# Attention pass: VectorE multiplies the messages of all 16 pieces, and ScalarE's row fetches double in number and in density

## The chip, the cores and the metric

One Trainium2 chip, one core. The number that counts is the device time in microseconds of that core, from the first to the last instruction. The kernel before takes 4334.12 us (median of 3 runs, 4333.52 to 4335.44).

## The reference

Two graph layers over N = 12500 nodes and 212500 edges sorted by destination. The change touches the second alone, a graph attention with 4 heads of 32 channels:

```python
xt = (x @ W.T + bias).reshape(n, H, C)
alpha = leaky_relu(alpha_src[row] + alpha_dst[col], 0.2)
amax = jax.ops.segment_max(alpha, col, num_segments=n)
ex = jnp.exp(alpha - amax[col])
denom = jax.ops.segment_sum(ex, col, num_segments=n)
msg = xt[row] * (ex / (denom[col] + 1e-16))[..., None]
out = jax.ops.segment_sum(msg, col, num_segments=n)
```

For each edge a row of `xt` (128 values and 4 source scores, 528 bytes) is fetched by its source node, weighted by its exponential, and summed over the edges of its destination.

## The kernel before, in words

The edges stand in 104 groups of 2048, 16 pieces of 128 edges each (an edge a partition). The first phase gathers rows of `rel_table` (512 bytes) group by group and adds them up; the second, the attention pass, gathers rows of `xt_table` into `G[:, slot, piece, :]`, four slots in a ring. One group (the last) goes through a short loop ahead of the others (`listed`); the other 103 (`MAIN`) are unrolled, one round each. In the round of group gr:

- **GpSimd** (POOL) gathers, one indirect DMA a piece (`gather`, L650), for a group later on. It needs the group's indices (`idx_ready`), and the messages of the group four back finished (`msg_ready`, `tail_ready`).
- **Piece 15 of some groups** comes without GpSimd: for groups with g % 8 in (2, 5, 7) SyncE fetches its 128 rows with 128 small DMAs (L542, `fetch_rows`), into one of three buffers; for the groups of `ACTED` ScalarE does the same (L823, `act_rows`), into one of two. `ACT_STEP[1]` is the step between such groups, `ACT_LEAD[1]` how many rounds before its own the fetch of a group begins, `ACT_EACH[1]` how many rows go out behind each round (index 1 is the attention pass, index 0 the first phase). Ahead of every 16 rows ScalarE loads their 16 addresses into registers (L480, in the helper `load_places`, from a line that L805 brings). ScalarE copies a fetched piece into `G` (`move_side`, L989) two rounds before the group's own.
- **VectorE** (DVE), in this order: `nodes(gr)` (the maximum over TensorE's result, L1518, up to L1521, which sets `node_ready`); in every fourth round `finish` for four blocks of nodes (up to L1643); `scores(gr+1)`, which waits for the next group's gathers (L1502, L1504); `edges(gr)`, which waits for `node_ps` (L1537 to L1544, which sets `z_ready`); `merge(gr-1)` (L1565, L1568); the picks (L1548); the messages M = G * w (L1554) in three instructions by `SLICES`; `prepare(gr+2)` (up to L1491).
- **ScalarE** (ACT), in `att_scalar`: turns the mask into `hit` (L941, an alias in `w_all`), the fading factors (L944), the exponentials (L949, L950) once `z_ready` has come, and then the messages of pieces 12 to 15, one ACTIVATE for each piece and head (L955, 16 of them). Behind it in its order: `move_side(gr+2)`, the copy of the indices (L797), the row fetches, and in every fourth round a store (L1004).
- **TensorE** (PE): `to_slots(gr)` (L1920, eight passes), which waits for `hit_sb` from ScalarE and `node_ready` from VectorE and sets `node_ps`; the maxima of the next group (L1899, L1904) and the turned mask (L1911); and the sums over the group's messages (L1935).

Of the kernel before, what the change touches and what calls it, by code (L numbers as in the profile page):

```python
# [15 lines left out]
HEADS, HC = 4, 32  # L16
BLOCKS = -(-N // P)
TAIL_ROWS = N - (BLOCKS - 1) * P
CHUNKS = 16
# [13 lines left out]
HD = HC + 1  # L33
RUNS = 4
MAIN = GROUPS - 1
SLOTS = 4
# [6 lines left out]
ROW_LAST = 98  # L43
SIDES = 3
LOADED = 32
ACT_STEP = (4, 8)
ACT_FIRST, ACT_LAST = 16, 96
ACT_ROWS = 16
ACT_SIDES = 2
ACT_LEAD, ACT_EACH = (2, 10), (32, 16)  # L50
QUADS = -(-(BLOCKS + SHIFT) // QUAD)
LAG = 2
AHEAD = GROUPS // SLOTS - LAG
FRONT = LAG * SLOTS - 1
BIG = float(2.0 ** 100)
SLICES = (0, 2, 7, 12)
ACT_FROM = SLICES[-1]
EPS = 1e-5
MAGIC = float(0x5F3759DF)
NEWTON = 3  # L60
# [7 lines left out]
ACT = mybir.ActivationFunctionType  # L68
# [23 lines left out]
def by_act(k, g):  # L92

    return ACT_FIRST <= g <= ACT_LAST and g % ACT_STEP[k] == 0


def by_rows(k, g):
    return by_sync(g) or by_act(k, g)
# [7 lines left out]
def pieces(k, g):  # L106
    return CHUNKS - 1 if by_rows(k, g) else CHUNKS
# [17 lines left out]
class Chain:  # L125


    def __init__(self, eng, sem, base=0):
        self.eng, self.sem, self.base, self.n = eng, sem, base, 0
# [14 lines left out]
class Attention:  # L144


    def __init__(self, sem, kind):
        self.miss_ready = sem(f"{kind}_miss_ready")
        self.top_ready = sem(f"{kind}_top_ready")
        self.max_ps = sem(f"{kind}_max_ps")  # L150
        self.hit_ps = sem(f"{kind}_hit_ps")
        self.hit_sb = sem(f"{kind}_hit_sb")
        self.node_ready = sem(f"{kind}_node_ready")
        self.node_ps = sem(f"{kind}_node_ps")
        self.fade_asked = sem(f"{kind}_fade_asked")
        self.fade_ready = sem(f"{kind}_fade_ready")
        self.z_ready = sem(f"{kind}_z_ready")
        self.w_ready = sem(f"{kind}_w_ready")
        self.wcol_ready = sem(f"{kind}_wcol_ready")
        self.msg_ready = sem(f"{kind}_msg_ready")  # L160
        self.tail_ready = sem(f"{kind}_tail_ready")
        self.pick_ready = sem(f"{kind}_pick_ready")
        self.sum_ps = sem(f"{kind}_sum_ps")

# [46 lines left out]
def build(nc, x, src, dst, typ, W_rel, W_self, b_conv, g1, b1n, g2, b2n, W1, b1, W2, b2,  # L211
# [8 lines left out]
    with ctx:  # L220
        sb = lambda name, shape, dt=f32: ctx.enter_context(nc.sbuf_tensor(name, shape, dt))
        pb = lambda name, shape, dt=f32: ctx.enter_context(nc.psum_tensor(name, shape, dt))
        sem = lambda name: ctx.enter_context(nc.semaphore(name))
# [60 lines left out]
        G = sb("G", [P, SLOTS, CHUNKS, XT])  # L284
        onehot = sb("onehot", [P, CHUNKS, P])
        M = sb("M", [P, CHUNKS, HEADS, HD])
# [119 lines left out]
        groups, listed = Attention(sem, "group"), Attention(sem, "listed")  # L406
# [15 lines left out]
        dve_stop, pe_stop, sp_stop, pool_stop, act_stop = (Stops(sem(f"{n}_stop")) for n in ("dve", "pe", "sp", "pool", "act"))  # L422
# [5 lines left out]
        def load_count(eng):  # L428

            return eng.value_load(count[0:1, 0:1], min_val=1, max_val=GROUPS)  # L430
# [19 lines left out]
        def load_redo_count(eng):  # L450

            return eng.value_load(redo_count[0:1, 0:1], min_val=1, max_val=QUADS)
# [150 lines left out]
        def _(pool):  # L603
# [61 lines left out]
            n = load_count(pool)  # L665
# [19 lines left out]
            n = load_count(pool)  # L685
# [6 lines left out]
            def att_gather(gr, s, first=False):  # L692
                pool.wait_ge(idx_ready[1], gr + 1)
                if not first:
                    pool.wait_ge(groups.msg_ready, (gr - SLOTS) * 3 + 3)
                    pool.wait_ge(groups.tail_ready, gr - SLOTS + 1)
                elif s == MAIN % SLOTS:
                    pool.wait_ge(rest_free, n + 1)
                pool_stop(pool)
                gather(xt_table, s, XT, gathered[1][s], pieces(1, gr))  # L700
# [11 lines left out]
        def _(act):  # L712
            a = nc.scalar
# [134 lines left out]
            n = load_count(act)  # L848
# [83 lines left out]
            n = load_redo_count(act)  # L932
# [2 lines left out]
            act.wait_ge(last_gathered[PARTS - 1], 16 * CHUNKS // PARTS)  # L935
            act.wait_ge(idx_turned, 1)
            first_indices(1, range(MAIN % SLOTS))
            def att_scalar(kind, n, k, s):

                act.wait_ge(kind.hit_ps, n + 1)  # L940
                a.activation(hit[:, :, :].rearrange("p j d -> p (j d)"), banks[4][:, 0:RUNS * P // 2].bitcast(bf16),  # L941
                             ACT.Copy, bias=1.0, scale=1.0 / BIG).then_inc(kind.hit_sb, 1)
                act.wait_ge(kind.fade_asked, n + 1)
                a.activation(fade[:, k, :, :], fade_arg[:, :, :], ACT.Exp).then_inc(kind.fade_ready, 1)  # L944
                act.wait_ge(kind.z_ready, n + 1)
                if kind is groups and (not isinstance(n, int) or n):
                    act.wait_ge(kind.sum_ps, n)
                act_stop(act)
                a.activation(banks[7][:, 0:CHUNKS * HEADS], z[:, :, :].rearrange("p c h -> p (c h)"), ACT.Exp).then_inc(kind.w_ready, 1)  # L949
                a.activation(M[:, :, :, HC:HD].rearrange("p c h o -> p c (h o)"), z[:, :, :], ACT.Exp).then_inc(kind.wcol_ready, 1)  # L950
                act.wait_ge(kind.wcol_ready, n + 1)
                act_stop(act)
                for c in range(ACT_FROM, CHUNKS):
                    for hd in range(HEADS):
                        ins = a.activation(M[:, c, hd, 0:HC], G[:, s, c, hd * HC:(hd + 1) * HC], ACT.Copy, scale=M[:, c, hd, HC:HD])  # L955
                ins.then_inc(kind.tail_ready, 1)

            def listed_index(i, free):

# [5 lines left out]
            n = load_count(act)  # L965
# [3 lines left out]
                         scale=0.0).then_inc(state_set, 1)  # L969
            with act.Fori(0, n) as i:  # L970
                ways, passes = load_rest(act, i)
                with act.Fori(0, ways) as u:
                    att_scalar(listed, passes + u, 1, MAIN % SLOTS)
                listed_index(i + 1, i + 2)
            act.wait_ge(rest_idx, n + 1)
            act_stop(act)
# [3 lines left out]
            def move_side(gr):  # L980

                if gr < MAIN and by_rows(1, gr):
                    b, there = rows_there(1, gr)
                    act.wait_ge(*there)
                    if gr >= SLOTS:
                        act.wait_ge(groups.msg_ready, (gr - SLOTS) * 3 + 3)
                        act.wait_ge(groups.tail_ready, gr - SLOTS + 1)
                    act_stop(act)
                    a.copy(G[:, gr % SLOTS, CHUNKS - 1, :], side[:, b, :]).then_inc(side_moved, 1)  # L989

            move_side(1)
            att_scalar(groups, 0, 0, 0)
            move_side(2)
            next_indices(1, 0, 0, fetched(1, 0))
            for i in range(0, (MAIN - 3) // SLOTS):
                for s in range(SLOTS):
                    gr = i * SLOTS + s + 1
                    att_scalar(groups, gr, (s + 1) % 2, (s + 1) % SLOTS)
                    move_side(gr + 2)
                    next_indices(1, gr, (s + 1) % SLOTS, fetched(1, gr))  # L1000
                    beside_rows(1, gr)
                    if s == 1 and i >= LAG:
                        act.wait_ge(fin_done, i - LAG + 1)
                        act.dma_start(out[first_of(i - LAG) * P:(first_of(i - LAG) + QUAD) * P, :].rearrange("(b p) d -> p b d", p=P),  # L1004
                                      A[:, :, :]).then_inc(s_out, 16)
            for gr in (MAIN - 2, MAIN - 1):
                att_scalar(groups, gr, gr % 2, gr % SLOTS)


        @block.vector  # L1010
        def _(dve):
# [520 lines left out]
            def edges(kind, c, n, s, k, late):  # L1532
# [19 lines left out]
                dve_stop(dve)  # L1552
                for lo, hi in zip(SLICES, SLICES[1:]):
                    v.tensor_tensor(M[:, lo:hi, :, 0:HC], G[:, s, lo:hi, 0:D].rearrange("p c (h k) -> p c h k", h=HEADS),  # L1554
# [138 lines left out]
        def _(pe):  # L1693
# [34 lines left out]
            for q in range(CHUNKS // 4):  # L1728
# [4 lines left out]
                for c in range(4):  # L1733
                    ins = t.transpose(banks[DST_BANKS[q]][:, c * GROUPS:(c + 1) * GROUPS], by_chunk(dst_flat, 4 * q + c), ident[0:GROUPS, 0:GROUPS])
# [61 lines left out]
            for c in range(H // P):  # L1796
                ins = t.matmul(banks[4][:, 2 * (XT + HEADS) + c:2 * (XT + HEADS) + c + 1], w1[:, c * P:(c + 1) * P], cols[:, 1:2], start=True, stop=True)
# [90 lines left out]
            n = load_redo_count(pe)  # L1888
# [34 lines left out]
            def sums(kind, n):  # L1923

                pe.wait_ge(kind.pick_ready, n + 1)
                pe.wait_ge(kind.wcol_ready, n + 1)
                pe_stop(pe)
                for c in range(CHUNKS):
                    if c in SLICES[:-1]:
                        pe.wait_ge(kind.msg_ready, n * 3 + SLICES.index(c) + 1)  # L1930
                        pe_stop(pe)
                    if c == ACT_FROM:
                        pe.wait_ge(kind.tail_ready, n + 1)
                        pe_stop(pe)
                    ins = t.matmul(banks[6][:, 0:XT], onehot[:, c, :], M[:, c, :, :].rearrange("p h k -> p (h k)"), start=(c == 0), stop=(c == CHUNKS - 1))  # L1935
                ins.then_inc(kind.sum_ps, 1)

# [9 lines left out]
            n = load_count(pe)  # L1947
            with pe.Fori(0, n) as i:
                ways, passes = load_rest(pe, i)
# [38 lines left out]
```

## Time and profile before

| | |
|---|---|
| median of 3 runs | 4334.12 us (4333.52 to 4335.44) |
| the profiled execution, its own time | 4337.83 us |
| its span, first to last instruction | 4335.7 us |
| busy in the span | POOL 71%, DVE 59%, PE 57%, ACT 20% |
| mean granted TensorE clock | 0.747 of full speed |

A row of the timeline gives the start and the length in us, the engine, the line, the operation, the tiles and their shapes, how many were merged into the row, and in brackets how long the engine sat idle before it and what ended that. ACTq and SPq are the issuing sides of ScalarE and SyncE, on which small DMAs and register loads stand. Tiles that share memory go by the first name: `w_all` for `hit`, `w` for `cand` and `prod`, `agg` for the running sums, `Z` for the node scores.

### The profile page before, as it was taken

To read this page: it belongs to the slowest core of one execution; us is meant where nothing else is said; L and a number is where in the kernel's file an instruction comes from. 1 tells how busy PE (TensorE), PEld (TensorE's weight loads), DVE (VectorE), ACT (ScalarE), POOL (GpSimd) and SP (SyncE) were. 2 spreads that over 40 slices of the span, in tenths; PEclk is the share of its full clock that TensorE was granted. 3 is DMA by queue.
4 is the path that set the end of the run, shared out by engine and by line. 5 is a ranking of instruction groups with operands and counts; after the bars stand their busy time and mean duration, and the time that the engine had idled before them with its cause. 6 is when DMAs were issued, how large, how long until landed. Compare 5 with 4: busy or idle time off the path is not lost.

```text
span 4335.7 us, 75126 instructions
## 1 busy us (share of the span) xinstructions
PE 2471.7 (57%) x13797; PEld 2084.2 (48%) x13902; DVE 2540.3 (59%) x7085; ACT 858.5 (20%) x2948; POOL 3080.1 (71%) x3252
## 2 busy tenths in 40 slices
PE   8823444444444444444445666666666666676675
PEld 3423343343443434434434566565565555565565
DVE  7742434444344443444345777777777777777777
ACT  5400111011110111101122222222222222222222
POOL 1077777777777777777747777777777777777774
PEclk9966677777677677777667777777877777777777
DMA  9622222222222222222213222222222222222221
GB/s 317 262 53 55 60 65 61 65 60 63 63 60 65 61 62 63 60 65 61 61 58 98 57 59 62 60 59 62 59 62 59 60 62 60 62 59 60 61 59 44
DMA packets 194370, 315.13 MB, mean 73 GB/s; under 512 B 70747, under 2 KB 125653, under 8 KB 193208
## 3 DMA queue, kind: packets, MB, share of 16 engines
q0 software_dynamic: 103104, 214.67, 21.3%
q1 hardware_dynamic: 38907, 68.15, 4.6%
q10 hardware_dynamic: 51890, 27.57, 2.3%
q14 instruction: 359, 2.94, 0.2%
q8 instruction: 110, 1.80, 0.2%
HBM read 238.52 MB, written 71.59 MB: 72 GB/s over the span
## 4 chain that ended last, share of the span: by engine, by line
POOL 37%; issue 22%; PE 22%; DVE 9%; ACTq 6%; ACT 2%; DMA 1%; DVEq 0%; POOLq 0%; SPq 0%
POOL G L650 37%; PE bank L1771 8%; ACTq L823 4%; PE quad L1816 3%; PE quad L1822 2%; ACTq L480 1%; PE quad L1811 1%; DVE A L1300 1%; PE quad L1858 1%; PE quad L1713 1%; PE bank L1713 1%; PE bank L1714 1%; PE quad L1714 1%; ACT w_all L892 1%; DVE stats L201 1%
## 5 line engine op out<-in xcount | busy, mean ns | idle before, releaser
L650 POOL DMA_INDIRECT G<-rel_table,idx x1590 | 1512.4, 951 | 631.4 <-issue 481.3
L650 POOL DMA_INDIRECT G<-xt_table,idx x1616 | 1530.9, 947 | 543.3 <-issue 543.3
L1904 PEld LDWEIGHTS quad<-ident,top 128*128 128x128 f32 x3328 | 581.7, 274 | 209.7 <-issue 208.9
L1904 PE MATMUL quad<-ident,top 128*128 128x128 f32 x3328 | 593.5, 361 | 132.6 <-DVEq L1505 132.6
L1935 PE MATMUL bank<-M,onehot 128*128 128x132 f32 x3328 | 440.7, 288 | 154.4 <-DVE M L1554 149.9
L1935 PEld LDWEIGHTS bank<-M,onehot 128*128 128x128 f32 x3328 | 406.5, 197 | 186.2 <-issue 186.2
L1265 DVE SCALAR_TENSOR_TENSOR agg<-bank,sel,agg 128x128 f32 x208 | 63.7, 347 | 689.2 <-PE bank L1771 664.3
L1771 PE MATMUL bank<-G,M 128*128 128x128 f32 x1616 | 266.4, 342 | 202.4 <-issue 187.9
L1920 PE MATMUL bank<-Z,w_all 128*128 128x8 f32 x832 | 161.1, 322 | 376.7 <-DVEq L1522 302.4
L955 ACT ACTIVATE M<-G,M 128x32 f32<-128x32 f32 x1664 | 363.8, 308 | 13.3
L1771 PEld LDWEIGHTS bank<-G,M 128*128 128x128 f32 x1616 | 262.6, 258 | 206.8 <-issue 206.8
L1920 PEld LDWEIGHTS bank<-Z,w_all 128*128 128x128 f32 x832 | 154.4, 278 | 393.9 <-issue 393.9
L1811 PE MATMUL quad<-ident,A 128*128 128x128 f32 x200 | 54.3, 427 | 502.9 <-DVE A L1300 502.9
L1811 PEld LDWEIGHTS quad<-ident,A 128*128 128x128 f32 x200 | 35.7, 216 | 510.9 <-issue 510.9
L1771 PE MATMUL bank<-G,onehot 128*128 128x128 f32 x1596 | 232.0, 315 | 56.0 <-issue 44.0
L1771 PEld LDWEIGHTS bank<-G,onehot 128*128 128x128 f32 x1596 | 229.3, 232 | 57.3 <-issue 57.3
L1518 DVE TENSOR_REDUCE tops<-quad 128x4 f32<-128x2048 f32 x104 | 238.4, 2292 | 26.9 <-DVE Z L1515 17.7
L1548 DVE TENSOR_TENSOR onehot<-iota,bank 128x2048 f32<-128x2048 f32 x104 | 237.9, 2288 | 3.8
L1554 DVE TENSOR_TENSOR M<-G,bank 128x640 f32<-128x640 f32 (+1 forms) x312 | 195.8, 683 | 18.3 <-DVE onehot L1548 18.3
L1375 DVE TENSOR_TENSOR agg<-agg,quad 128x512 f32<-128x512 f32 (+1 forms) x25 | 16.9, 677 | 297.1 <-PE quad L1858 297.1
L1853 PE MATMUL quad<-ident,w_all 128*128 128x128 f32 x98 | 25.3, 409 | 282.9 <-ACT w_all L892 281.6
L878 ACT ACTIVATE Y<-quad 128x512 f32<-128x512 f32 x50 | 29.9, 597 | 757.3 <-PE quad L1811 757.3
(324 smaller groups left out, 3715.8 us busy)
## 6 DMA issues: line engine op xcount, KB each, us to landing
side<-rel_table SPq DMA_DIRECT2D x4736, 0.5 KB
side<-xt_table SPq DMA_DIRECT2D x4736, 0.5 KB
rel_table<-G SPq DMA_DIRECT2D x98, 512.0 KB, 3.4
side<-rel_table ACTq DMA_DIRECT2D x2688, 0.5 KB
G<-xt_table,idx POOLq DMA_INDIRECT x1616, 7.2
G<-rel_table,idx POOLq DMA_INDIRECT x1606, 2.6
side<-xt_table ACTq DMA_DIRECT2D x1408, 0.5 KB
xt_table<-w_all ACTq DMA_DIRECT2D x23, 264.0 KB
```

Of the source, the lines that this page charges most:

```text
L650: g.indirect_dma_start(out=G[:, s, c, 0:width], out_offset=None, in_=table, in_offset=bass.IndirectOffsetOnAxis(ap=idx[:, s, c:c + 1], axi ...
L823: act.dma_start(row_into(k, SIDES + b, p + j), row_at(k, places[j])).then_inc(acted[k][b], 16)
L955: ins = a.activation(M[:, c, hd, 0:HC], G[:, s, c, hd * HC:(hd + 1) * HC], ACT.Copy, scale=M[:, c, hd, HC:HD])
L1518: c.step(v.tensor_reduce(tops[:, :], quad[:, :].rearrange("p (j h e) -> p h j e", j=RUNS, h=HEADS), AX.XY, ALU.max))
L1548: v.tensor_tensor(onehot[:, :, :], iota1[:, :].rearrange("p (o e) -> p o e", o=1).to_broadcast([P, CHUNKS, P]), pick_key[:, k, :].rearrang ...
L1554: v.tensor_tensor(M[:, lo:hi, :, 0:HC], G[:, s, lo:hi, 0:D].rearrange("p c (h k) -> p c h k", h=HEADS), banks[7][:, lo * HEADS:hi * HEADS] ...
L1771: ins = t.matmul(banks[5 + k][:, 0:D], picks[k][:, c, :], rows_of, start=(c == 0), stop=(c == CHUNKS - 1))
L1811: ins = t.transpose(banks[0][:, j * P:(j + 1) * P], A[:, j, :], ident[:, :])
L1816: t.matmul(banks[1 + c % 2][:, :], w1[:, c * P:(c + 1) * P], tT, start=True, stop=True).then_inc(up_ps, 1)
L1904: ins = t.matmul(banks[j][:, hd * P:(hd + 1) * P], top[:, j, hd:hd + 1].to_broadcast([P, P]), ident[:, :], start=False, stop=(hd == HEADS ...
L1920: ins = t.matmul(banks[5][:, j * 2 * HEADS:(j + 1) * 2 * HEADS], hit[:, j, :], Z[:, 1:3, :].rearrange("p a h -> p (a h)"), start=True, sto ...
L1935: ins = t.matmul(banks[6][:, 0:XT], onehot[:, c, :], M[:, c, :, :].rearrange("p h k -> p (h k)"), start=(c == 0), stop=(c == CHUNKS - 1))
```

## The change

VectorE multiplies the messages of all 16 pieces (the third of its three instructions grows from 5 pieces to 9); ScalarE's 16 multiplies and their semaphore go. ScalarE fetches piece 15 of groups 16, 20, ..., 96 instead of 16, 24, ..., 96, beginning 6 rounds ahead instead of 10, with 32 rows behind each of four rounds instead of 16 behind each of eight.

```diff
-ACT_STEP = (4, 8)
+ACT_STEP = (4, 4)
-ACT_LEAD, ACT_EACH = (2, 10), (32, 16)
+ACT_LEAD, ACT_EACH = (2, 6), (32, 32)
-SLICES = (0, 2, 7, 12)
-ACT_FROM = SLICES[-1]
+SLICES = (0, 2, 7, 16)
...
                 if not first:
                     pool.wait_ge(groups.msg_ready, (gr - SLOTS) * 3 + 3)
-                    pool.wait_ge(groups.tail_ready, gr - SLOTS + 1)
...
                 a.activation(M[:, :, :, HC:HD].rearrange("p c h o -> p c (h o)"), z[:, :, :], ACT.Exp).then_inc(kind.wcol_ready, 1)
-                act.wait_ge(kind.wcol_ready, n + 1)
-                act_stop(act)
-                for c in range(ACT_FROM, CHUNKS):
-                    for hd in range(HEADS):
-                        ins = a.activation(M[:, c, hd, 0:HC], G[:, s, c, hd * HC:(hd + 1) * HC], ACT.Copy, scale=M[:, c, hd, HC:HD])
-                ins.then_inc(kind.tail_ready, 1)
...
                         pe.wait_ge(kind.msg_ready, n * 3 + SLICES.index(c) + 1)
                         pe_stop(pe)
-                    if c == ACT_FROM:
-                        pe.wait_ge(kind.tail_ready, n + 1)
-                        pe_stop(pe)
```

ScalarE in the attention pass, one round with `move_side`, row fetches and the load of the next line, before:

```order
L941 ACTIVATE w_all<-bank 128x512
L944 ACTIVATE fade<-fade_arg 128x8
L949 ACTIVATE bank<-z 128x64
L950 ACTIVATE M<-z 128x64
L955 ACTIVATE M<-G,M 128x32 x16
L989 COPY G<-side 128x132
L797 CAST idx<-idx_all 128x16
L480 TENSOR_LOAD line
L823 DMA side<-xt_table 1x528 x16
L805 DMA line<-row_places 1x128
```

The same place in the changed kernel (line numbers are its own):

```order
L938 ACTIVATE w_all<-bank 128x512
L941 ACTIVATE fade<-fade_arg 128x8
L946 ACTIVATE bank<-z 128x64
L947 ACTIVATE M<-z 128x64
L979 COPY G<-side 128x132
L794 CAST idx<-idx_all 128x16
L478 TENSOR_LOAD line
L820 DMA side<-xt_table 1x528 x16
L478 TENSOR_LOAD line
L820 DMA side<-xt_table 1x528 x16
L802 DMA line<-row_places 1x128
```

The 16 ACTIVATEs are gone, and between this round's exponentials and the next round's `hit` (the first row) stand two address loads and 32 DMAs instead of one and 16.

VectorE, from the end of the edge scores to the end of the messages, before:

```order
L1544 TENSOR_SCALAR z<-z 128x64
L141 REGISTER_ALU
L1548 TENSOR_TENSOR onehot<-iota,bank 128x2048
L1554 TENSOR_TENSOR M<-G,bank 128x8x32
L1554 TENSOR_TENSOR M<-G,bank 128x20x32 x2
```

And in the changed kernel:

```order
L1534 TENSOR_SCALAR z<-z 128x64
L140 REGISTER_ALU
L1538 TENSOR_TENSOR onehot<-iota,bank 128x2048
L1544 TENSOR_TENSOR M<-G,bank 128x8x32
L1544 TENSOR_TENSOR M<-G,bank 128x20x32
L1544 TENSOR_TENSOR M<-G,bank 128x36x32
```

The last of the three grows from 20x32 to 36x32 values a partition; nothing else moves. On GpSimd the gathers of the attention pass fall by 10, one for each of the groups 20, 28, ..., 92. TensorE's order is unchanged.

## Rows read from the trace of the kernel before

**Rows 1.** GpSimd's lines over the attention pass, 2271.0 to 4295.1 us

```profile
L650 POOL DMA_INDIRECT G<-xt_table,idx x1616 | 1530.9, 947 | 543.3 <-issue 543.3
```

**Rows 2.** GpSimd's timeline: the first and the last gather of that pass

```profile
2271.06 0.95 POOL L650 DMA_INDIRECT G<-xt_table,idx  x1 [50.24 <-issue]
...
4294.05 0.95 POOL L650 DMA_INDIRECT G<-xt_table,idx  x1 [0.31 <-issue]
```

**Rows 3.** VectorE's timeline: `scores` of groups 39, 46, 47 and 48, and `edges` of round 45

```profile
3072.34 0.59 DVE L1502 TENSOR_TENSOR w<-G,w 128x256 f32<-128x256 f32 x1
...
3208.46 0.61 DVE L1502 TENSOR_TENSOR w<-G,w 128x256 f32<-128x256 f32 x1 [2.09 <-DMA G<-xt_table,idx]
...
3209.78 1.01 DVE L1537 TENSOR_TENSOR w<-w,bank 128x512 f32<-128x512 f32 x1 [0.26 <-DVE top L1504]
...
3212.33 0.20 DVE L1544 TENSOR_SCALAR z<-z 128x64 f32<-128x64 f32 x1
...
3227.68 0.60 DVE L1502 TENSOR_TENSOR w<-G,w 128x256 f32<-128x256 f32 x1
...
3246.03 0.61 DVE L1502 TENSOR_TENSOR w<-G,w 128x256 f32<-128x256 f32 x1 [1.03 <-DMA G<-xt_table,idx]
```

**Rows 4.** Line L1502 in 3072.3 to 3227.7: idle before it

```profile
  DMA G<-xt_table,idx: 12.0, 7
```

**Rows 5.** Line L1554, the messages: duration ns min/median/max, first and last start

```profile
L1554 DVE TENSOR_TENSOR M<-G,bank x312: 420/814/816, 2311.5 to 4321.2; 128x640 f32<-128x640 f32 x104, 128x256 f32<-128x256 f32 x52
```

**Rows 6.** ScalarE's timeline, round 45 and the start of round 46

```profile
3212.73 0.23 ACT L949 ACTIVATE bank<-z 128x64 f32<-128x64 f32 x1 [6.06 <-DVEq L1545]
...
3213.32 3.50 ACT L955 ACTIVATE M<-G,M 128x32 f32<-128x32 f32 x16
...
3216.73 0.28 ACT L989 COPY G<-side 128x132 f32<-128x132 f32 x1
...
3217.23 5.07 ACTq L823 DMA_DIRECT2D side<-xt_table  x15
3222.33 0.27 ACTq L805 DMA_DIRECT2D line<-row_places  x1
3222.66 0.60 ACT L941 ACTIVATE w_all<-bank 128x512 f32<-128x512 bf16 x1 [5.54 <-issue]
```

**Rows 7.** VectorE's and TensorE's timeline: `node_ready`'s last step and `to_slots`, round 46

```profile
3224.36 0.17 DVE L1521 SCALAR_TENSOR_TENSOR Z<-Z 128x8 f32<-128x8 f32 x1
...
3224.69 1.80 PE L1920 MATMUL bank<-Z,w_all 128*128 128x8 f32 x8 [3.52 <-DVEq L1522]
```

**Rows 8.** ScalarE's timeline in the first phase: two blocks of 32 rows

```profile
1508.04 12.10 ACTq L823 DMA_DIRECT2D side<-rel_table  x32
...
1532.41 0.19 ACT L845 CAST idx<-idx_all 128x16 uint32<-128x16 int32 x1
1533.21 12.60 ACTq L823 DMA_DIRECT2D side<-rel_table  x32
```

**Rows 9.** Line L480, the address loads of the whole kernel: duration ns min/median/max

```profile
L480 ACTq TENSOR_LOAD <-line x256: 1179/1198/1877, 448.8 to 4146.6; - x128
```

**Rows 10.** ScalarE's and SyncE's timeline, round 13: the piece of group 15

```profile
2548.80 48.60 SPq L542 DMA_DIRECT2D side<-xt_table  x128
...
2598.54 0.30 ACT L989 COPY G<-side 128x132 f32<-128x132 f32 x1 [3.49 <-DMA side<-xt_table]
...
2599.86 0.79 ACTq L823 DMA_DIRECT2D side<-xt_table  x2
...
2599.95 0.26 SPq L542 DMA_DIRECT2D side<-xt_table  x1
```

**Rows 11.** ScalarE's timeline, the store behind round 46

```profile
3240.88 0.42 ACTq L1004 DMA_DIRECT2D out<-A  x1
```

**Rows 12.** The page: line L1920, `to_slots`, busy us, mean ns

```profile
L1920 PE MATMUL bank<-Z,w_all 128*128 128x8 f32 x832 | 161.1, 322 | 376.7 <-DVEq L1522 302.4
```

**Rows 13.** GpSimd's timeline, a gather during the messages of round 45

```profile
3217.04 0.94 POOL L650 DMA_INDIRECT G<-xt_table,idx  x1 [0.30 <-issue]
```

More of the change, by code:

```diff
@@ L160, in __init__ @@
         self.msg_ready = sem(f"{kind}_msg_ready")
-        self.tail_ready = sem(f"{kind}_tail_ready")
         self.pick_ready = sem(f"{kind}_pick_ready")
@@ L937, in _, with att_scalar @@
             first_indices(1, range(MAIN % SLOTS))
-            def att_scalar(kind, n, k, s):
+            def att_scalar(kind, n, k):
                 act.wait_ge(kind.hit_ps, n + 1)
@@ L972, in _ @@
                 with act.Fori(0, ways) as u:
-                    att_scalar(listed, passes + u, 1, MAIN % SLOTS)
+                    att_scalar(listed, passes + u, 1)
                 listed_index(i + 1, i + 2)
@@ L986, in move_side @@
                         act.wait_ge(groups.msg_ready, (gr - SLOTS) * 3 + 3)
-                        act.wait_ge(groups.tail_ready, gr - SLOTS + 1)
                     act_stop(act)
@@ L991, in _ @@
             move_side(1)
-            att_scalar(groups, 0, 0, 0)
+            att_scalar(groups, 0, 0)
             move_side(2)
@@ L997, in _ @@
                     gr = i * SLOTS + s + 1
-                    att_scalar(groups, gr, (s + 1) % 2, (s + 1) % SLOTS)
+                    att_scalar(groups, gr, (s + 1) % 2)
                     move_side(gr + 2)
@@ L1006, in _ @@
             for gr in (MAIN - 2, MAIN - 1):
-                att_scalar(groups, gr, gr % 2, gr % SLOTS)
+                att_scalar(groups, gr, gr % 2)
         @block.vector
```

## Prediction

> **What bounds the kernel now.** I read GpSimd's lines first. Through the whole attention pass, 2271.06 to 4295.0 us, it issues 1616 gathers, and the reader is to see that its only idle time is "issue", a fixed gap behind every gather [rows 1]. From the first to the last start [rows 2] the pitch is (4294.05 - 2271.06) / 1615 = 1.2526 us a piece. So a round with 16 pieces takes 20.04 us and one with 15 takes 18.79, whatever the other engines do; GpSimd never waits for a slot.
>
> Then VectorE. Between `scores` of group 39 and of group 47 lie 8 rounds and 3227.68 - 3072.34 = 155.34 us [rows 3]. GpSimd's count is the same: groups 40 to 47 hold 4 groups of 15 and 4 of 16, 124 pieces, 155.3 us. VectorE's slack in these 8 rounds is what it waits for gathers, 12.0 us [rows 4], so it has 143.3 us of work and small waits, 17.9 a round. It is uneven: the round with `finish` goes from 3208.46 to 3227.68 = 19.22 without a wait, the next takes 3246.03 - 3227.68 - 1.03 = 17.32 [rows 3]. GpSimd bounds the pass at 19.41 us a round; VectorE is 1.5 behind it.
>
> Last ScalarE, 20% busy by the table and yet in a ring with the others. In round 45 `z_ready` comes at 3212.53 (end of L1544) [rows 3]; then follow its exponentials at 3212.73, 16 multiplies, 16 row DMAs to 3222.30, and `hit` of the next round from 3222.66 to 3223.26 [rows 6]. `node_ready` comes at 3224.53 and `to_slots` starts at 3224.69 [rows 7]. So `hit` is ready 1.3 us before anybody wants it. That margin is where the change bites.
>
> **What it removes.** Ten gathers, groups 20, 28, ..., 92: 10 x 1.2526 = -12.5 us if GpSimd stays the bound. Eight rounds then hold 123 pieces, 154.07 us, 19.26 a round.
>
> **What it adds on VectorE.** The short form of the multiply (256 values) takes 420 ns, the long one (640) 815 [rows 5], 1.03 ns a value; 512 values more cost 0.53 us a round. 8 rounds of work become 143.3 + 4.3 = 147.6, still under 154.07. Its cover is the wait for gathers; without that cover it would cost 0.53 x 103 = 55 us. Only behind the last gather is it bare: rounds 101 and 102, +1.1 us. The sums on TensorE end some 0.5 later, and their reader is a merge in the next round, far off. The round with `finish` takes 19.22 + 0.53 = 19.75.
>
> **What it removes on ScalarE.** 16 ACTIVATEs, 3.50 us [rows 6], and a semaphore that never came last, as VectorE's own messages end after them.
>
> **What it adds on ScalarE.** In rounds 10 to 93 each round issues 32 rows and two address loads. Behind them in ScalarE's order stands `hit` of the next round; TensorE's `to_slots` waits for it, VectorE's `edges` for that, and ScalarE's next exponentials and rows for `edges`. That is a closed ring, with these terms:
> - `z_ready` to the exponentials: 3212.73 - 3212.53 = 0.20; then an address load, median 1.20 [rows 9], with 0.15 of dispatch: first row after 1.55. Bounds: 1.4 (load at once) and 2.0 (load only behind the copy, as in round 13, where copy to first row is 2599.86 - 2598.54 = 1.32 [rows 10]; in the first phase the load began beside the copy, 0.80 from its start to the first row [rows 8]).
> - 32 rows: the attention pass has no such block, the first phase has: 12.10 and 12.60 with the second load inside [rows 8]. I take 12.3.
> - `hit`: 0.05 and 0.60 [rows 6].
> - the hop to TensorE, 3224.69 - 3224.53 = 0.16 [rows 7], and one of the same size back to VectorE, 0.15.
> - `to_slots`: 1.80 in this round [rows 7], 161.1 / 104 = 1.55 on average [rows 12]. I take 1.7, between the two and nearer to the round read.
> - `edges`: 3212.53 - 3209.78 = 2.75 [rows 3].
>
> Sum: 1.55 + 12.3 + 0.65 + 0.16 + 1.7 + 0.15 + 2.75 = 19.26 us. With all low ends (1.4, 12.1, 1.55) it is 18.8; with all high ends (2.0, 12.6, 1.80) 20.1. Once in four rounds the store stands in it too, 0.42 [rows 11] and a gap, 0.46; the line load, 0.27 [rows 6], falls in the round that VectorE's `finish` stretches to 19.75 anyway. Mean of four: (3 x 19.26 + 0.46 + 19.75) / 4 = 19.50, against GpSimd's 19.26. So the ring becomes the bound by 0.24 us a round, over the 80 rounds 14 to 93: 19 us of lag.
>
> **SyncE adds a step ahead of that.** In round 13 ScalarE waits in `move_side` for SyncE's rows of group 15 until 2598.54 [rows 10]; SyncE's pace, 128 rows in 48.6 us [rows 10], is unchanged. Now 32 rows are queued behind that wait instead of 16: 2598.54 + 1.32 + 12.3 + 0.65 + 0.16 + 1.7 + 0.15 + 2.75 = 2617.6 for `z_ready` of round 14, where GpSimd's line allows 2610.0: group 46 is the last of 747 pieces, 2271.06 + 747 x 1.2526 = 3206.8, and its round had `z_ready` at 3212.53, 5.8 behind; group 15 is the last of 266 pieces, 2604.3, and 5.8 more is 2610.0. That is 7.6 us of lag, and some 8 once the short rounds behind it are counted; later the lag itself gives SyncE time.
>
> **What comes back.** GpSimd runs on into free slots while the ring lags. From round 94 no rows stand in the ring; VectorE needs 147.6 us for 8 rounds, where GpSimd's groups 95 to 102 (125 pieces) would take 156.6: 9 us are caught up.
>
> **Sum.** -12.5 + 8 + 19 - 9 + 1.1 = +6.6 us. The profiled execution took 4337.83 us, so one like it would take 4344.4; the median of the runs is 3.7 lower than the profiled one, so 4340.7. I predict 4341 us. In terms of the mean m of four rounds the sum is 80 x (m - 19.26) - 12.4, never under -11.4.
>
> **VectorE and GpSimd together.** The row first: the gather that runs during the messages of round 45 takes 0.94 us with a gap of 0.30 [rows 13], the same as the mean of the pass, 0.947 [rows 1]; so longer messages cost GpSimd nothing. The Trainium skill ("SBUF — State Buffer", section "SBUF: two separate sides") says that GpSimd cannot write a DMA's descriptors while VectorE runs an operation in a two-port mode, since the pair of ports is locked for the whole instruction. If such a lock held for these multiplies, GpSimd would lose their added 0.53 us in each of 103 rounds, +55 - 12.5 + 1 = +43; that is the last rival. By that rule, the trace does not show these multiplies to be of that kind.
>
> **The rivals.**
> - *GpSimd keeps the bound* (faster). The place is the ring, the price its length: below 19.0 us for the plain ring (mean 19.3 or less) the lag is caught up or nearly so and the ten pieces come out. For it: `to_slots` at its mean and rows at 12.1 give 1.55 + 12.1 + 0.65 + 0.16 + 1.55 + 0.15 + 2.75 = 18.91, mean 19.24. That gives -11.4 to -8.7: 4323 to 4325. Against: TensorE's pass was 1.8 in the round read, and nothing in the ring may be late.
> - *The ring is 19.5 or longer* (slower). The load waits for the copy (+0.45), or the blocks run at 12.6. Ring 19.6: mean (58.8 + 0.46 + 19.9) / 4 = 19.79, +30: 4364. With all the high ends, ring 20.1: mean (60.3 + 0.46 + 20.4) / 4 = 20.29, +70: 4404.
> - *SyncE binds again and again*: it feeds three groups of 8 and needs 3 x (2599.95 - 2548.80) = 153.5 us for them [rows 10], against 154.07; were ScalarE held at every such group, as at group 15, each hold would put up to 3 us in the ring, ten times, +30 at the most. Any lag of the ring relieves it; I count it within the case above.
> - *Messages lock GpSimd out*: 4377, against rows 13.
> - That the gathers don't fall by ten is excluded; the program's order shows it.
>
> **Chances.** The ring between 19.0 and 19.5, my forecast, 0.62 (4325 to 4356; 4341 likeliest). GpSimd keeps the bound 0.17. Ring of 19.5 or more, SyncE in it, 0.19. Lock 0.02. What a measurement can tell from no change is 0.2%, 8.7 us: faster below 4325.5, which is a ring under 19.0; slower above 4342.8, a ring over 19.29. Of the forecast about 0.42 lies within, 0.19 above. So faster 0.18, same 0.42, slower 0.40. The range: 4324 takes in the whole of the first rival but its end, and 4364 the ring at 19.6; outside remain 0.05 below and some 0.13 above.
>
> **What the profile of the changed kernel would show.** Gathers of the pass 1606 at 1.2526 pitch; if the ring binds, `to_slots` starts with `hit` and not with `node_ready`, VectorE's idle time stands before L1537 (its line there L1527) on TensorE and no longer before L1502 on gathers in rounds 14 to 93, and GpSimd has gaps only if its lead runs over the slots. ScalarE's blocks of 32 rows at 12.1 to 12.6. Third multiply 0.42 + 896 x 1.03 ns = 1.34 us. `z_ready` of round 14 near 2617. After round 93 rounds of 18 us without waits for gathers. If instead VectorE still waits for gathers in most rounds, the first rival holds. What would make me wrong most easily is a tenth of a microsecond in the ring: each moves the end by 6 us.

## The result: 28 us slower, and the profile after

The changed kernel takes 4361.68 us (median of 4 runs, 4358.55 to 4369.01), the kernel before 4333.82 us on the same chip: ratio 1.0065, 95% interval 1.0053 to 1.0076. The profiled execution took 4369.01 us, its span 4366.9, 31.2 us more than the span before.

GpSimd's row of the page (busy us, mean ns, idle before and its cause), and its first gather in the pass and its last, from its timeline:

```profile
L648 POOL DMA_INDIRECT G<-xt_table,idx x1606 | 1523.2, 948 | 565.5 <-issue 560.3
```

```profile
2268.29 0.94 POOL L648 DMA_INDIRECT G<-xt_table,idx  x1 [50.07 <-issue]
...
4305.96 0.95 POOL L648 DMA_INDIRECT G<-xt_table,idx  x1 [0.30 <-issue]
```

Ten gathers fewer, as promised, each as long as before [rows 1]; yet the last one starts 11.9 us later than it did [rows 2], although the pass began 2.8 us earlier. GpSimd no longer sets the pace. Who does, the waits of 2610 to 4200 us show (us in total, times, longest):

```profile
PE bank L1910 <- ACT w_all L938: 504.7, 81, 12.5
...
DVE w L1527 <- PE bank L1910: 99.7, 66, 6.4
```

`to_slots` (L1910) now waits for `hit` in 81 rounds, and VectorE's `edges` (L1527) for `to_slots`; in the kernel before VectorE waited for gathers, ahead of `scores`, in nearly every round [rows 4], and `to_slots` for `node_ready` [rows 7]. ScalarE's timeline, rounds 45 and 46 of the changed kernel:

```profile
3229.72 0.23 ACT L946 ACTIVATE bank<-z 128x64 f32<-128x64 f32 x1 [5.21 <-DVEq L1535]
...
3231.22 12.24 ACTq L820 DMA_DIRECT2D side<-xt_table  x32
3243.49 0.27 ACTq L802 DMA_DIRECT2D line<-row_places  x1
3243.81 0.60 ACT L938 ACTIVATE w_all<-bank 128x512 f32<-128x512 bf16 x1 [13.39 <-issue]
...
3249.66 0.23 ACT L946 ACTIVATE bank<-z 128x64 f32<-128x64 f32 x1 [5.16 <-DVEq L1535]
...
3251.28 12.10 ACTq L820 DMA_DIRECT2D side<-xt_table  x32
3263.41 0.42 ACTq L994 DMA_DIRECT2D out<-A  x1
3263.88 0.60 ACT L938 ACTIVATE w_all<-bank 128x512 f32<-128x512 bf16 x1 [13.51 <-issue]
```

TensorE's and VectorE's timeline behind that last row, the rest of the ring:

```profile
3264.62 1.85 PE L1910 MATMUL bank<-Z,w_all 128*128 128x8 f32 x8 [6.37 <-ACT w_all L938]
```

```profile
3249.26 0.19 DVE L1534 TENSOR_SCALAR z<-z 128x64 f32<-128x64 f32 x1
...
3266.62 1.02 DVE L1527 TENSOR_TENSOR w<-w,bank 128x512 f32<-128x512 f32 x1 [1.95 <-PE bank L1910]
...
3269.16 0.20 DVE L1534 TENSOR_SCALAR z<-z 128x64 f32<-128x64 f32 x1
```

One turn, from `z_ready` at 3249.45 to 3269.36: 19.91 us. In it the first row goes out after 1.83, the 32 rows take 12.10, the store and the gap behind it 0.50, `hit` 0.60, the hop 0.14, `to_slots` 1.85, the hop back 0.15, `edges` 2.74. No link of this chain waits for anything outside it.

One link depends on TensorE's clock. The rows below are the stretches of `to_slots`, first two in the kernel before (rounds 46 and 47), then three in the changed kernel (rounds 46 to 48). Each gives its length, TensorE's busy time with the count of matmuls, the granted clock, and the DMA engines' busy share and GB/s:

```profile
3224.69:3226.49 1.80, 1.80 (x8) 0.51 0.36 75
3244.10:3245.13 1.03, 1.03 (x8) 1.00 0.20 46
```

```profile
3244.56:3246.41 1.85, 1.85 (x9) 0.50 0.19 43
3264.62:3266.47 1.85, 1.85 (x9) 0.50 0.82 205
3284.07:3285.92 1.85, 1.85 (x9) 0.50 0.24 59
```

At the lower level of the clock (0.5, which is 1.2 GHz) `to_slots` takes 1.85 us, at the upper one (1.0, 2.4 GHz) 1.03. In rounds 22 to 92 of the kernel before, 40 of the 71 stood at 0.50 to 0.51, 24 at 0.80 or more (these took 1.20 us or less), and seven between. In the changed kernel all 71 stood at 0.50. There TensorE had stood idle for 4.7 to 6.9 us ahead of `to_slots`; in the kernel before it was mostly 3.5 us, and either level followed.

**Where the 31 us are.** VectorE's timeline of the changed kernel, the `z_ready` of rounds 14, 94 and 101:

```profile
2615.10 0.20 DVE L1534 TENSOR_SCALAR z<-z 128x64 f32<-128x64 f32 x1
...
4200.50 0.20 DVE L1534 TENSOR_SCALAR z<-z 128x64 f32<-128x64 f32 x1
...
4330.90 0.19 DVE L1534 TENSOR_SCALAR z<-z 128x64 f32<-128x64 f32 x1
```

The kernel before has for round 94:

```profile
4163.48 0.20 DVE L1544 TENSOR_SCALAR z<-z 128x64 f32<-128x64 f32 x1
```

80 rounds in 4200.70 - 2615.30 = 1585.4 us, 19.82 each. Against GpSimd's 19.26 that is a lag of 0.56 x 80 = 45 us. Before them stands the step of round 13: GpSimd's line allows `z_ready` of round 14 at 2268.29 + 266 x 1.2526 + 5.8 = 2607.3, it came at 2615.3, 8.0 later. Behind them VectorE catches up: the seven rounds from `z_ready` of round 94 to that of round 101 take 4331.09 - 4200.70 = 130.4 us against 4300.83 - 4163.68 = 137.2 before, 6.8 back. The end, from `z_ready` of round 101 to the last instruction, is 35.8 against 34.9, +0.9. The sum -12.5 + 8.0 + 45 - 6.8 + 0.9 = +34.6, less the 2.8 us by which the first phase happened to be shorter, is 31.8, against 31.2 in the spans.

### The profile page after: what moved, and what is told of

Read it like the earlier page. It is cut to its first block, busy times and chain, and to the rows that moved or that the text cites. A ratio compares the mean times of both kernels' runs of the same rounds, so it can differ in the third digit from the quotient of the medians.

```text
span 4366.9 us, 75882 instructions
## 1 busy us (share of the span) xinstructions
PE 2441.8 (56%) x13901; PEld 2058.3 (47%) x13902; DVE 2610.8 (60%) x7085; ACT 484.3 (11%) x1294; POOL 3070.7 (70%) x3242
## 4 chain that ended last, share of the span: by engine, by line
PE 24%; ACTq 22%; DVE 22%; issue 20%; POOL 6%; ACT 4%; DVEq 1%; DMA 1%; POOLq 0%; SPq 0%
ACTq L820 18%; PE bank L1761 8%; POOL G L648 6%; ACTq L478 4%; PE quad L1806 3%; PE bank L1910 3%; DVE w L1527 2%; PE quad L1812 2%; DVE edge L1530 1%; DVE M L1544 1%; DVE onehot L1538 1%; DVE tops L1508 1%; DVE A L1290 1%; PE quad L1801 1%; PE quad L1848 1%
## 5 line engine op out<-in xcount | busy, mean ns | idle before, releaser
L1894 PEld LDWEIGHTS quad<-ident,top 128*128 128x128 f32 x3328 | 530.3, 248 | 71.6 <-issue 63.5
L1894 PE MATMUL quad<-ident,top 128*128 128x128 f32 x3328 | 519.4, 330 | 28.3 <-DVEq L1495 28.3
L1922 PE MATMUL bank<-M,onehot 128*128 128x132 f32 x3328 | 452.5, 289 | 119.8 <-DVE M L1544 115.0
L1910 PE MATMUL bank<-Z,w_all 128*128 128x8 f32 x832 | 183.6, 349 | 594.4 <-ACT w_all L938 521.5
L1910 PEld LDWEIGHTS bank<-Z,w_all 128*128 128x128 f32 x832 | 176.8, 314 | 611.6 <-issue 611.6
L1801 PEld LDWEIGHTS quad<-ident,A 128*128 128x128 f32 x200 | 35.8, 217 | 511.4 <-issue 511.4
L1544 DVE TENSOR_TENSOR M<-G,bank 128x256 f32<-128x256 f32 (+2 forms) x312 | 251.2, 859 | 18.3 <-DVE onehot L1538 17.8
L1889 PE MATMUL quad<-ident,w_all 128*128 128x512 bf16 x416 | 191.2, 614 | 16.9 <-DVEq L1483 16.9
L938 ACT ACTIVATE w_all<-bank 128x512 f32<-128x512 bf16 x104 | 62.1, 597 | 1192.4 <-issue 1125.8
```

Source lines behind the costliest of these rows:

```text
L1801: ins = t.transpose(banks[0][:, j * P:(j + 1) * P], A[:, j, :], ident[:, :])
L1889: t.matmul(banks[j][:, :], miss[:, k, j, :], ident4[:, :, :].rearrange("p h e -> p (h e)"), start=True, stop=False)
L1894: ins = t.matmul(banks[j][:, hd * P:(hd + 1) * P], top[:, j, hd:hd + 1].to_broadcast([P, P]), ident[:, :], start=False, stop=(hd == HEADS ...
L1910: ins = t.matmul(banks[5][:, j * 2 * HEADS:(j + 1) * 2 * HEADS], hit[:, j, :], Z[:, 1:3, :].rearrange("p a h -> p (a h)"), start=True, sto ...
```

## Experiments

The names for the two accounts are those of the expectations: the ring, and its rivals, VectorE's longer multiplies and the traffic of small DMAs. The kernel before took 4328.98 us beside the first four, 4329.14 beside the last four, which ran on another chip. The changed kernel was run again among the last four; a form of the first four is set against it by how far each is from the kernel before on its own chip.

### The multiplies alone

```diff
-ACT_STEP = (4, 4)
+ACT_STEP = (4, 8)
-ACT_LEAD, ACT_EACH = (2, 6), (32, 32)
+ACT_LEAD, ACT_EACH = (2, 10), (32, 16)
```

(against the changed kernel)

> Only the VectorE half of the change: it multiplies all 16 pieces, and ScalarE fetches as before (groups 16, 24, ..., 96, 16 rows behind each of eight rounds). Ring theory (the loss is the closed ring of ScalarE's 32 rows, hit, to_slots, edges and the exponentials): no ring binds, GpSimd keeps the bound with the same 1616 gathers, 8 rounds 155.3 us, and only the last two rounds grow by 0.53 us each: 4335 us, +1 over the kernel before. Rival, VectorE's longer multiplies are the loss (directly, or because they disturb GpSimd): most of the measured +28 us is here already, 4350 to 4362 us.

4331.27 us, ratio 1.0003 (0.9994 to 1.0013). VectorE's part costs nothing that can be measured. GpSimd's waits in 2610 to 4163 us are its fixed gap and nothing else:

```profile
POOL G L648 <- issue: 379.0, 1242, 0.3
```

The longest is 0.3 us, with 0.53 us more of multiplies in every round. This rules out VectorE's longer multiplies as the loss by themselves, and with them the lock among the prediction's rivals.

### The fetches alone

```diff
-ACT_STEP = (4, 8)
+ACT_STEP = (4, 4)
-ACT_LEAD, ACT_EACH = (2, 10), (32, 16)
+ACT_LEAD, ACT_EACH = (2, 6), (32, 32)
```

(against the kernel before)

> Only the fetch half: ScalarE still multiplies pieces 12 to 15 and fetches 32 rows behind each of rounds 10 to 93. Ring theory: the 16 multiplies stand in the ring too, first row about 4.1 us after z_ready instead of 1.7, no more than partly hidden by the address load, so the ring is 4.1 + 12.3 + 0.65 + 0.15 + 1.85 + 0.15 + 2.75 = 22 us, 80 rounds 2.7 us over GpSimd's 19.26: about 4540 us, +200. If the rows start while the last multiplies are still running (the address load beside them), 3.3 + 12.3 and the rest, 21.1 us: about 4475. Rival, VectorE's multiplies are the loss: this one comes out faster than before, near 4323 us.

4497.83 us, ratio 1.0386 (1.0369 to 1.0404): +169 us with the same ten gathers saved. ScalarE's timeline, one round:

```profile
3625.61 2.87 ACT L955 ACTIVATE M<-G,M 128x32 f32<-128x32 f32 x13
3628.30 0.47 ACTq L823 DMA_DIRECT2D side<-xt_table  x1
...
3629.51 10.93 ACTq L823 DMA_DIRECT2D side<-xt_table  x29
...
3640.79 0.60 ACT L941 ACTIVATE w_all<-bank 128x512 f32<-128x512 bf16 x1 [11.39 <-issue]
```

The first row starts while the last multiplies still run, 3.50 us after `z_ready` (3624.80), so they lengthen the ring by less than their own 3.5 us. From `z_ready` of round 14 (2611.92) to round 94 (4334.91) a round takes 21.54 us, halfway between the two accounts, and so is the time, nearly. So the two halves of the change belong together: the fetches need the multiplies off ScalarE, and taking them off was worth 1.7 us of ring a round. It was not enough.

### A shorter ring: one load of 32 addresses

```diff
-ACT_ROWS = 16
+ACT_ROWS = (16, 32)
...
-                for p in range(lo, hi, ACT_ROWS):
+                for p in range(lo, hi, ACT_ROWS[k]):
```

> The changed kernel, but in the attention pass ScalarE loads 32 addresses at once instead of twice 16. SyncE's load of 32 took 2.12 us in the trace, two loads of 16 take 2.4, so the ring is 0.28 us shorter in three of four rounds (in the fourth VectorE's finish binds): 80 x 0.21 = 17 us less, 4345 us. Rival, more small DMAs in flight disturb the gathers or VectorE, and the ring has slack: no change, 4362 us.

4324.44 us, ratio 0.9989 (0.9980 to 0.9999). That is 42 us less than the changed kernel as run again below (-4.5 against +37.6), two and a half times what was expected. ScalarE's timeline, one round:

```profile
3558.93 0.23 ACT L946 ACTIVATE bank<-z 128x64 f32<-128x64 f32 x1 [4.99 <-DVEq L1535]
...
3561.23 10.70 ACTq L820 DMA_DIRECT2D side<-xt_table  x32
3571.98 0.60 ACT L938 ACTIVATE w_all<-bank 128x512 f32<-128x512 bf16 x1 [12.55 <-issue]
```

The exponentials start 0.20 after `z_ready` in both. From their start to the first row it is 2.30 us here and 1.50 in the changed kernel (3231.22 - 3229.72), 0.8 more for the longer load; but the block lasts 10.70 instead of 12.24, 1.54 less. The second load had cost more than the 1.2 us counted for it: in the changed kernel a load inside the block takes about 1.29 us, and the row behind it 0.47 instead of 0.23. On average over rounds 22 to 92 the first row of a plain round (neither `finish` nor a store) comes 0.94 us later and the block is 1.57 shorter, and the round takes 18.93 us instead of 19.53. 80 rounds (2611.53 to 4157.87) take 19.33 each instead of 19.82: 39 of the 42 us. The ring is where the time is. It still binds here: in 2610 to 4158 us `to_slots` waits for `hit` 80 times, 440.7 us in all.

### The ring opened: `hit` between two blocks of 16 rows

```diff
-                    att_scalar(groups, gr, (s + 1) % 2)
+                    att_rest(groups, gr, (s + 1) % 2)
...
-                    beside_rows(1, gr)
+                    beside_rows(1, gr, lambda: att_hit(groups, gr + 1))
...
+                        act_rows(k, target, n * each, n * each + each // 2)
+                        middle()
+                        act_rows(k, target, n * each + each // 2, (n + 1) * each)
```

(`att_hit` is the activation that makes `hit`, `att_rest` the rest of `att_scalar`, `middle` the third argument)

> The changed kernel, but ScalarE makes the next round's hit between the two blocks of 16 rows instead of behind both. The same instructions in number. Ring theory: hit is ready some 8 us after z_ready, well before node_ready, so the ring is open; GpSimd gets the bound back with its ten gathers less: 4323 us (4334 - 12.5 + 1.1, and up to 3 more where VectorE's finish rounds lag). Rival, traffic or VectorE's length is the loss: 4355 to 4362 us as in the changed kernel.

4318.57 us, ratio 0.9975 (0.9965 to 0.9986): 10.4 us under the kernel before and 48 under the changed one (run again), with the same instructions in another order. The multiplies of VectorE and the small DMAs are those of the changed kernel, so neither of the two rivals accounts for its loss. ScalarE's timeline, one round, and the waits of 2610 to 4146 us:

```profile
3628.41 5.48 ACTq L820 DMA_DIRECT2D side<-xt_table  x16
3633.94 0.60 ACT L950 ACTIVATE w_all<-bank 128x512 f32<-128x512 bf16 x1 [6.32 <-issue]
3635.34 5.37 ACTq L820 DMA_DIRECT2D side<-xt_table  x16
```

```profile
POOL G L648 <- issue: 374.7, 1228, 0.3
...
PE bank L1928 <- ACT w_all L950: 51.7, 10, 5.9
DVE w L1510 <- DMA G<-xt_table,idx: 43.5, 31, 2.8
```

`hit` is done 7.8 us after `z_ready` (3626.71) instead of 14.6 (the mean of plain rounds in the changed kernel), and `to_slots` waits for it in 10 rounds instead of 81. Those ten are rounds 21, 29, ..., 93, in which ScalarE is held for SyncE's rows (below) and its own first row comes only 7.1 to 8.3 us after `z_ready`. VectorE waits for gathers again, GpSimd never stops, and 80 rounds take 19.23 us each, GpSimd's pace.

### Half the groups, the same density

```diff
-ACT_STEP = (4, 4)
+ACT_STEP = (4, 8)
```

> The changed kernel with the step of 8 again (groups 16, 24, ..., 96), but still 32 rows behind each of four rounds, so four rounds of eight carry 32 rows and four none. Ring theory: the ring binds for four rounds at 19.8 us (a lag of about 4 us against GpSimd's 19.41), and in the next four VectorE catches up at about 18.3 us a round (4.4 us back); GpSimd keeps the bound over eight rounds: +1 to +3 over the kernel before. If instead a ring longer than GpSimd's round cost its excess every time it occurs, 44 rounds times 0.4 us: +18 or more.

4330.72 us, ratio 1.0004 (0.9995 to 1.0013). In four rounds of eight the ring binds (rounds 66 to 69 took 20.20, 19.77, 19.26 and 20.17 us), in the four behind them VectorE takes 18.20, 17.99, 18.78 and, with `finish`, 20.07, and GpSimd's only waits are its gap (378.5 us in 1240 times, 0.3 at the longest). The time is 1.6 us over the kernel before, within the +1 to +3 expected. Four rounds of a ring longer than GpSimd's round cost nothing here, where the mean over eight rounds is 19.30.

### The copy behind the rows

```diff
-                    move_side(gr + 2)
                     next_indices(1, gr, (s + 1) % SLOTS, fetched(1, gr))
                     beside_rows(1, gr)
+                    move_side(gr + 2)
```

> The changed kernel, with ScalarE's copy of the fetched piece (move_side) behind the rows of its round instead of ahead of them, so that its wait for SyncE's rows in round 13 holds neither rows nor hit. Step theory: the lag of that one round, 5 to 8 us, disappears and nothing else changes: 5 to 8 us less than the changed kernel. If the holds come back later because the lag is smaller, nothing is seen of them either, since they stand behind the rows and the copy's length moves from the hidden side into the ring by 0.2 us in five of eight rounds, at most 0.1 x 80 = +8: then the two cancel.

4365.17 us, 1.6 under the changed kernel beside it, which is within the spread of the runs (4364.4 to 4369.7): the two cancel, the second branch. `z_ready` of round 14 came at 2607.28 instead of 2612.67 (the changed kernel run again), so the step went, 5.4 us (about 1 us of it is a shorter first phase); but the mean of the 80 rounds rose from 19.83 to 19.90, 6.3 us. A new wait shows in the waits of 2610 to 4200 us:

```profile
DVE w L1492 <- ACT G L979: 22.6, 32, 1.3
```

`scores` now waits in 32 rounds for the copy, which comes late behind the rows.

### Both remedies

```diff
+                        if middle is not None and j == ACT_ROWS[k] // 2:
+                            middle()
```

(inside the loop over 32 rows, with the single load; the rest as in the two forms above)

> One load of 32 addresses, 16 rows, hit, 16 rows: both remedies. The ring is open as with two loads, so by the ring theory the shorter block brings no more than the few microseconds that the held rounds cost: 4316 to 4319 on a chip where the kernel before takes 4329, that is 10 to 12 us under it, and equal to the two-load form within 3 us. If the row block as such were still on the path it would gain again 20 us.

4318.99 us, ratio 0.9976 (0.9967 to 0.9985), the same as with two loads. Once the ring is open the length of the block is off the path; what bounds is GpSimd, whose only waits in 2610 to 4147 us are its gap, 0.3 us at the longest.

### The changed kernel again

> The changed kernel unaltered, on the same chip as the other three, to set them against: 28 us over the kernel before, as first measured, within 4.

4366.76 us, ratio 1.0086 (1.0072 to 1.0100), +37.6 us, more than the 24 to 32 expected. Its pass shows the same ring, 19.83 us a round; the kernel before was 4.7 us faster here than in the first comparison, the changed one 5 slower than its first median. How much of that is the chip was not tried.

## Why the prediction was right where it was, and what was mis-sized

The measured 4361.7 lies in the range (4324 to 4364), close to its upper end, and 21 us above the time named. It lies outside the forecast's own case (4325 to 4356, chance 0.62) and inside the case of its rival, a ring of 19.5 or longer (0.19). "No change" and "slower" had 0.42 and 0.40; it is slower. That the range held is in part luck: the changed kernel run again took 4366.8, 37.6 over the kernel before, and that would have been outside.

- **What bounds the kernel before**: held. In the two forms with an open ring GpSimd's pitch is 1.251 and 1.252 us from its first to its last gather, and it sets the pace again (19.23 and 19.26 us a round, against 19.26 worked out).
- **What is removed**: the ten gathers, -12.5 us, came out nearly in full in the two forms with an open ring: -10.4 and -10.1 us measured, with -11.4 worked out.
- **VectorE's multiplies**: held. The three take 2.42 us in round 46 from the first start to the last end, the longest 1.35 for 1.34 foreseen; the +0.53 is hidden, 4331.3 against 4329.0 alone; the bare part at the end +0.9 for +1.1 foreseen.
- **The ring**: the mechanism held in each link, and this is the term that was mis-sized. The forecast was 19.50 us over four rounds, measured 19.82, and 80 x 0.32 = 26 us is the gap between +6.6 and the span's +31 (the other differences nearly cancel). By kind of round (means over rounds 22 to 92): plain 19.53 instead of 19.26, with `finish` 20.04 instead of 19.75, with the store 20.18 instead of 19.72. The plain rounds link by link: `to_slots` took 1.85 for 1.7, 0.15 of the 0.27; the first row came at 1.64 for 1.55, 0.09; the 32 rows took 12.31 for 12.3; from the end of `to_slots` to the next `z_ready` it was 2.94 for 2.90. In the round with the store the first row came at 1.83, since that is also the round that begins a new group, with its waits and copy ahead of the load.
- **`to_slots`, the largest part of it**: the prediction took 1.7, between the 1.80 of the round read and the mean of 1.55. That mean was no duration of its own but a mixture of two, 1.85 and 1.03, at the two levels of the granted clock; the ring had the slow one in every round. It decides on which side the ring falls: with 1.03 the plain ring would be 19.53 - 0.82 = 18.7 us by these rows, an estimate, and under GpSimd's 19.26. That the longer wait for `hit` is what keeps the clock low was not tried; all that is shown is that the two stand together in all 71 rounds.
- **The case "19.5 or longer"**, by the prediction's own line, holds for the plain ring by 0.03 us. Neither of the two causes that it named was the main one: the blocks ran at 12.31 and not 12.6, and the first row came 0.09 late and not 0.45.
- **The round with `finish`**: 19.75 was the one round read, 19.22, with 0.53 on top. It measured 20.04. Where no such ring binds (the multiplies alone, and `hit` between the blocks) it takes 19.95 and 19.94, so 0.2 us of the 0.29 are VectorE's own. They go with `tensor_scalar` instructions that lengthened, those of the lines L1481, L1504, L1517 and L1629, together by 0.27 us in such a round over their mean in the kernel before; the other instructions of the round, apart from the longer multiply, kept their lengths within 0.02 us. The group of L1504 in 3500 to 4100 us, where the same instruction (L1514) had a mean of 254 ns in the kernel before:

```profile
L1504 DVE TENSOR_SCALAR Z<-am,sel 128x8 f32 x30 | 10.1, 337 | 31.9 <-DVE w_all L1481 19.2 <-issue 12.7
```

- **The step of round 13**: foreseen 8 us, measured 8.0; with the copy moved behind the rows 5.4 of it went. But removing it gained nothing, since the ring's mean rose by as much.
- **What comes back**: 6.8 us for 9. VectorE's rounds alone took 18.6 us instead of 18.45, and there were seven and not eight of them between the last ring round and the last gather.
- **GpSimd runs on into free slots**: held to 3335 us; then its lead was used up and it stopped in 26 places for 32 us in all, 24.5 beyond its fixed gap, which cost nothing while the ring bound.
- **SyncE binding again and again**: counted within another case, and it shows only where the ring is open. There ScalarE waited 28 times for SyncE's rows:

```profile
ACT G L994 <- DMA side<-xt_table: 79.1, 28, 6.3
```

  What that costs was not separated; the form misses -11.4 by 1 us, less than its interval can tell.
- **The lock between VectorE and GpSimd**: the gathers did not lengthen (948 ns against 947), so the rival falls. The reverse holds: gathers lengthen VectorE's `tensor_scalar` instructions. These are rows of GpSimd's and VectorE's timeline of the changed kernel, L1504 twice, each behind the last gather that started before it:

```profile
3594.76 0.94 POOL L648 DMA_INDIRECT G<-xt_table,idx  x1 [0.30 <-issue]
...
3595.35 0.35 DVE L1504 TENSOR_SCALAR Z<-am,sel 128x8 f32 x1 [0.87 <-DVE w_all L1481]
...
3614.79 0.94 POOL L648 DMA_INDIRECT G<-xt_table,idx  x1 [0.31 <-issue]
...
3615.65 0.23 DVE L1504 TENSOR_SCALAR Z<-am,sel 128x8 f32 x1 [1.86 <-issue]
```

  In 2610 to 4200 us L1504 ran 80 times. The 53 that began 0.48 to 0.64 us after the start of a gather took 0.30 us or more (up to 0.46), and all of them ended 0.94 to 0.95 us after that start, whenever they had begun; the other 27 took 0.23 to 0.28. In the kernel before, 13 of 82 were lengthened, and they too ended at 0.94 to 0.95. By these ends the instruction waits until a fixed point of the gather (no run moved the gathers alone, so the evidence is this alignment), and the ring of the changed kernel brings it there more often. The multiplies, which are `tensor_tensor`, did not lengthen. The Trainium skill ("SBUF — State Buffer", section "Who interferes with whom") says that `tensor_scalar` can enter a mode that takes the pair of ports shared with GpSimd, that `tensor_tensor` has no such mode and contends only with GpSimd's reads, when both its inputs are in SBUF, and that whoever issues first holds the pair for the whole instruction. The trace agrees in who waits and who does not; the lengthened L1504 wait for a part of the gather, not for all of its 0.94 us. At 0.2 us a round with `finish` and 20 such rounds this is worth some 4 us here, an estimate.

## What to carry to other kernels

An engine that is 20% busy can still set the pace, if what it issues stands between two links of a closed chain: look for the ring, add up its whole turn, and compare that with the bounding engine's round, not the busy shares. Where the sum comes within a few tenths of the bound and the turn repeats 80 times, take each term from many rounds of its kind and not from one, since a tenth is 6 us here; and where a term of TensorE has two durations, look at the granted clock beside each before taking a mean. And before a long block of issues is shortened, move the one instruction that others wait for ahead of it: the order alone was worth 48 us, and turned a loss of 28 to 38 into a gain of 10.

## What the runs showed of the hardware that was not expected

- A load of 16 addresses between two blocks of row DMAs costs more than the 1.2 us that a load takes ahead of the first row: 32 rows with one load ahead of them took 10.5 to 11.1 us over rounds 22 to 92, with a second load inside 12.1 to 12.7. The load inside takes about 1.29 us, and the row behind it 0.47 instead of 0.23.
- The eight small matmuls of `to_slots` take 1.03 or 1.85 us, with the granted clock at 1.0 or at 0.5. In the changed kernel, where TensorE waits for `hit` before them, it was 1.85 at 0.50 in all of rounds 22 to 92 (349 ns a matmul on average over the kernel, where it was 322 [rows 12]). What decides between the two levels after the shorter idle time of the kernel before was not tried.
- A `tensor_scalar` of VectorE that begins 0.48 to 0.64 us after the start of a gather on GpSimd ends 0.94 to 0.95 us after that start (53 of 53 of L1504 in the changed kernel), so one of 0.23 us can take up to 0.46; the gather itself keeps its 0.95 us.
